# Layer 0 of a CIN tower: four tiles per chunk in three rounded passes, with GpSimd making the rest parts

## The diff under test

The first tile of items 0 (its only one), 3, 5 and 7 is computed as three rounded passes: VectorE rounds the product to zh, GpSimd subtracts to get zl in front of its folds, and TensorE multiplies w0h by zh, w0l by zh and w0h by zl. In the chunk that the first chunk prepares, the items aren't split, and of the next one item 0 isn't. The parts w0h and w0l of the four weight tiles are made at the start by ScalarE and VectorE. The ring z is gone: the product is written over xs in place, and a slot is reloaded once TensorE has used it. The hidden layers of the top network lie in g_sb instead of z.

```diff
@@ -72,6 +72,11 @@
 ITEM_AFTER = {1: 0, 6: 1, 11: 2, 16: 3, 22: 4, 29: 5, 37: 6, 44: 7, 51: 8}
+SPLIT_ITEMS = (0, 3, 5, 7)
+SPLIT_TILES = tuple(T0 - 1 if r == 0 else QT * (r - 1) for r in SPLIT_ITEMS)
+SPLITS = len(SPLIT_ITEMS)
+FIRST_FOLD_AFTER = {3: (1,), 7: (2,), 11: (3,)}
+FOLD_AFTER = {0: ((0, 3),), 3: (0,), 4: ((0, 5),), 7: ((0, 7), 1), 11: ((1, 0), 2), 15: (3,)}
 HB = GPQ // 2
 GF = FIELDS + 1
 HP = P // 2
...
@@ -156,7 +161,10 @@
         w2_sb = sb("w2_sb", [P, W2RING, W2F, H])
         xi = sb("xi", [P, 2, NC])
         xs = sb("xs", [P, ZRING, QT, NC])
-        z = sb("z", [P, ZRING, QT, NC])
+        zh = sb("zh", [P, NC], F32R)
+        zl = sb("zl", [P, NC], F32R)
+        w0h = sb("w0h", [P, SPLITS, H], F32R)
+        w0l = sb("w0l", [P, SPLITS, H], F32R)
         x1h = sb("x1h", [P, 2, NC], F32R)
         x1l = sb("x1l", [P, 2, NC], F32R)
         x0t_sb = sb("x0t_sb", [P, 2, 2, P])
...
@@ -175,6 +183,7 @@
         bias_sums = sb("bias_sums", [P, 3])
         ids_sb = acc[:, 0, 0:NCHUNK * GATHERS // H, :].rearrange("p n h -> p (n h)").bitcast(I32)
+        split_w0 = w0_sb[:, SPLIT_TILES[1]:T0:SPLIT_TILES[2] - SPLIT_TILES[1], :]
         w1_raw = g_sb[:, 0:FIELDS, :]
         w0b_sb = batch_sb[:].rearrange("p a b n -> p (a b n)")[:, 0:T0 * H]\
             .rearrange("p (t o) -> p t o", o=H)
...
@@ -184,9 +193,9 @@
         wt2_sb = flat[:, 3 * TOP1:3 * TOP1 + M1 * TOP2].rearrange("p (k m) -> p k m", m=TOP2)
         dense_sb = flat[0:DENSE, 3 * TOP1 + M1 * TOP2:3 * TOP1 + M1 * TOP2 + BATCH]
         wt1d_sb = xi[0:DENSE, 0, :]
-        zflat = z[:].rearrange("p a b n -> p (a b) n")
-        h1_sb = zflat[:, 0:M1, :]
-        h2_sb = zflat[:, M1:M1 + M2, :]
+        gflat = g_sb[:].rearrange("p f b -> p (f b)")[:, 0:(M1 + M2) * BATCH].rearrange("p (m b) -> p m b", b=BATCH)
+        h1_sb = gflat[:, 0:M1, :]
+        h2_sb = gflat[:, M1:M1 + M2, :]
         y_sb = acc[0:1, 0, 0:BATCH // H, :].rearrange("p n h -> p (n h)")
         w2_rest = batch_sb[:].rearrange("p a b n -> p (a b n)")[:, 0:(W2P - W2RING) * W2F * H]\
...
@@ -282,7 +295,10 @@
         half_ps = [acc0[:, 0:HALF], g_ps[:, 0:HALF]]
         xs_half = xs[:].rearrange("p a b n -> p a (b n)").rearrange("p a (t n) -> p a t n", n=HALF)
-        z_half = z[:].rearrange("p a b n -> p a (b n)").rearrange("p a (t n) -> p a t n", n=HALF)
+
+        def split_count(g, c, r):
+
+            return at(g, c, SPLITS, SPLIT_ITEMS.index(r) - SPLITS)
         def slot_gathers(s, uses):
...
@@ -337,7 +353,7 @@
                     sp.wait_ge(x0_stored[s], 64 * g + 64 * (c // GC + 1))
                     load_xi(s, c % 2)
                 for r in items:
-                    sp.wait_ge(z_ready, at(g, c, ITEMS, r - ZRING + 1 + EXTRA))
+                    sp.wait_ge(z_used, at(g, c, ITEMS, r - ZRING + 1 + EXTRA))
                     load_xs(s, r)
             def load_half(m):
...
@@ -349,7 +365,7 @@
                 for k in range(m * HALF_ITEMS, (m + 1) * HALF_ITEMS):
                     tiles = half_tiles(k)
                     if k >= ZRING:
-                        sp.wait_ge(z_ready, k - ZRING + 1)
+                        sp.wait_ge(z_used, k - ZRING + 1)
                     for s2 in range(2):
                         first = x0_first[m][T0 * s2 + tiles[0]:T0 * s2 + tiles[0] + FIELDS, :]
                         src = bass.AP(first.tensor, first.offset, [[HALF, FIELDS], [1, len(tiles) * HALF]])
...
@@ -379,7 +395,7 @@
             run_chunks(sp, chunk)
-            sp.wait_ge(z_ready, ITEMS * NCHUNK + EXTRA)
+            sp.wait_ge(z_used, ITEMS * NCHUNK + EXTRA)
             sp.dma_start(wt1_sb, wt1[0:3 * H, :].rearrange("(k p) m -> p k m", p=H)).then_inc(top_loaded, 16)
             sp.dma_start(wt1d_sb, wt1[3 * H:3 * H + DENSE, :]).then_inc(top_loaded, 16)
             sp.dma_start(wt2_sb, wt2.rearrange("(k p) m -> p k m", p=P)).then_inc(top_loaded, 16)
...
@@ -392,6 +408,12 @@
         def _(pool):
             pool.wait_ge(rows_ready, 1)
+            def make_zl(g, c, r):
+
+                pool.wait_ge(zh_ready, split_count(g, c, r))
+                nc.gpsimd.tensor_tensor(zl[:], xs[:, r % ZRING, 0, :], zh[:].bitcast(F32), ALU.subtract)\
+                    .then_inc(zl_ready, 1)
+
             def gather(chunk, copies, s, first=False, fold_after={}, fold=None):
                 nc.gpsimd.tensor_copy(rows_chunk[:, s, :], rows_sb[:, bass.ds(GATHERS * chunk, GATHERS)])\
                     .then_inc(rows_copied, 1)
...
@@ -403,8 +425,8 @@
                         out=xg[:, s, j * DIM:(j + 1) * DIM], out_offset=None, in_=table,
                         in_offset=bass.IndirectOffsetOnAxis(ap=rows_chunk[:, s, j:j + 1], axis=0))\
                         .then_inc(gathered_first if first and j < HALF_GATHERS else gathered[s], 16)
-                    if j in fold_after:
-                        fold(fold_after[j])
+                    for q in fold_after.get(j, ()):
+                        fold(q)
             def fold(g, c, q):
...
@@ -435,11 +457,15 @@
                         pool.wait_ge(x0t_done, at(g, c, 1, 0))
                         pool.wait_ge(x0_stored[s], 64 * g + 64 * ((c + AHEAD) // GC))
                     gather(GC * g + c + AHEAD, GC * g + c + AHEAD + 1, s,
-                           fold_after={3: 1, 7: 2, 11: 3} if k == 0 else {3: 0, 7: 1, 11: 2, 15: 3},
-                           fold=lambda q: fold(g, c, q))
+                           fold_after=FIRST_FOLD_AFTER if k == 0 else FOLD_AFTER,
+                           fold=lambda q: fold(g, c, q) if isinstance(q, int) else make_zl(g, c + q[0], q[1]))
                 else:
-                    for q in range(NQ):
-                        fold(g, c, q)
+                    for after in FOLD_AFTER.values():
+                        for q in after:
+                            if isinstance(q, int):
+                                fold(g, c, q)
+                            elif k + 1 + q[0] < NCHUNK:
+                                make_zl(g, c + q[0], q[1])
             run_chunks(pool, chunk)
...
@@ -487,6 +513,8 @@
             act.wait_ge(x0t_first_done, 1)
             nc.scalar.activation(x0t_sb[:, 0, 0, :], x0t_ps, ACT.Copy).then_inc(x0t_first_ready, 1)
+            act.wait_ge(w0_ready, 1)
+            nc.scalar.activation(w0h[:], split_w0, ACT.Copy).then_inc(w0h_ready, 1)
             make_half_x1(0, x1_first_ready)
             make_w1h(W1P // 2)
             act.wait_ge(x0t_done, 1)
...
@@ -610,11 +638,9 @@
                     dve.wait_ge(xi_loaded[0], 32)
                 s = HALF_RING[k]
                 dve.wait_ge(xs_loaded[s], 32 * (HALF_RING[:k].count(s) + 1))
-                if k >= ZRING:
-                    dve.wait_ge(z_used, k - ZRING + 1)
                 tiles = len(half_tiles(k))
                 m = k // HALF_ITEMS
-                nc.vector.tensor_tensor(z_half[:, s, 0:tiles, :],
+                nc.vector.tensor_tensor(xs_half[:, s, 0:tiles, :],
                                         xi[:, 0, m * HALF:(m + 1) * HALF].unsqueeze(1).to_broadcast([P, tiles, HALF]),
                                         xs_half[:, s, 0:tiles, :], ALU.mult).then_inc(z_ready, 1)
...
@@ -637,11 +663,16 @@
                 per = ITEMS // ZRING
                 extra = HALF_RING.count(r % ZRING) - per
                 dve.wait_ge(xs_loaded[r % ZRING], at(g, c, 32 * per, 32 * (per + r // ZRING + 1 + extra)))
-                dve.wait_ge(z_used, at(g, c, ITEMS, ITEMS + r - ZRING + 1 + EXTRA))
                 tiles = len(item_tiles(r))
-                nc.vector.tensor_tensor(z[:, r % ZRING, 0:tiles, :],
+                nc.vector.tensor_tensor(xs[:, r % ZRING, 0:tiles, :],
                                         xi[:, par, :].unsqueeze(1).to_broadcast([P, tiles, NC]),
                                         xs[:, r % ZRING, 0:tiles, :], ALU.mult).then_inc(z_ready, 1)
+                if split and r in SPLIT_ITEMS:
+
+                    used = max([s + 1 for s in SPLIT_ITEMS if s < r], default=max(SPLIT_ITEMS) + 1 - ITEMS)
+                    dve.wait_ge(z_used, at(g, c, ITEMS, ITEMS + used + EXTRA))
+                    dve.wait_ge(z_ready, at(g, c, ITEMS, ITEMS + r + 1 + EXTRA))
+                    nc.vector.tensor_copy(zh[:], xs[:, r % ZRING, 0, :]).then_inc(zh_ready, 1)
             def split_x1(g, c):
...
@@ -659,6 +690,8 @@
                 make_w1l(p)
             for k in range(HALF_ITEMS):
                 make_half_item(k)
+            dve.wait_ge(w0h_ready, 1)
+            nc.vector.tensor_tensor(w0l[:], split_w0, w0h[:].bitcast(F32), ALU.subtract).then_inc(w0l_ready, 1)
             split_half_x1(0, x1_first_ready, x1_first_split, x1_first_summed)
             make_w1l(W1P // 2)
             make_half_item(HALF_ITEMS)
...
@@ -717,7 +750,7 @@
                         make_half_item(FIRST_MAKE_HALF_AFTER[j])
                     if k == 0:
                         for r in FIRST_MAKE_ITEM_AFTER.get(j, ()):
```

(33 more changed lines are left out.)

## The computation

```python
BATCH, FIELDS, DIM = 512, 64, 16                # embeddings gathered from 64 tables
e = stack([tbl_f[ids[:, f]] for f in range(64)], axis=1)          # (512, 64, 16) f32
x = e
for W, b in ((W0, b0), (W1, b1), (W2, b2)):     # W0 (128, 64*64), W1 and W2 (128, 128*64)
    z = einsum('bhd,bfd->bhfd', x, e).reshape(512, h * 64, 16)
    x = einsum('oc,bcd->bod', W, z) + b[None, :, None]
    outs.append(x.sum(axis=2))
y = relu(relu([outs, dense] @ W_top1 + b_top1) @ W_top2 + b_top2) @ W_top3   # (512, 1)
```

## The kernel as it stood

| | |
|---|---|
| time, median of 3 | 1135.32 us (1134.02 to 1140.88) |
| the profiled execution: its time, its span | 1141.91 us, 1140.1 us |
| TensorE matmul busy | 1098.9 us (96%) |
| TensorE weight loads | 767.0 us (67%) |
| VectorE | 855.8 us (75%) |
| ScalarE | 904.8 us (79%) |
| GpSimd | 683.7 us (60%) |
| granted TensorE clock, mean | 0.996 |
| share of the DMA engines, queue of the loads and stores of x0 (q1) | 28.9% |
| load of xs, 256 KB, from issue to landing, median | 3.9 us |

### Its profile

The page is one execution under the profiler, slowest core; times in us unless marked ns, Lnnn a source line. Parts: engine busy times, 40 slices in busy tenths (PEclk is TensorE's granted clock), DMA queues, the critical chain, the costliest instruction groups (busy, mean ns, idle before and its releaser), DMA issues. The chain is left out here.

```text
span 1140.1 us, 17525 instructions
## 1 busy us (share of the span) xinstructions
PE 1098.9 (96%) x4518; PEld 767.0 (67%) x4518; DVE 855.8 (75%) x1508; ACT 904.8 (79%) x3242; POOL 683.7 (60%) x612
## 2 busy tenths in 40 slices
PE   1899999999999999999999999999999999999999
PEld 0675576676767767666667867666676876666746
DVE  3596989788885678888786577888787577878950
ACT  1586788888986689898988589888888678889942
POOL 7888988876675447768584365858676422333320
PEclk9999999999999999999999999999999999999989
DMA  6736333324334333333334523333343523312020
GB/s 224 196 93 154 96 89 80 90 70 102 99 101 125 101 86 77 86 78 89 89 102 108 141 76 87 76 86 77 86 113 85 164 61 84 83 29 86 1 110 1
DMA packets 53496, 107.82 MB, mean 95 GB/s; under 512 B 11505, under 2 KB 25201, under 8 KB 52498
## 3 DMA queue, kind: packets, MB, share of 16 engines
q1 hardware_dynamic: 36994, 87.71, 28.9%
q10 hardware_dynamic: 8208, 16.86, 4.7%
q0 software_dynamic: 8192, 2.11, 2.0%
HBM read 102.44 MB, written 4.20 MB: 94 GB/s over the span
## 5 line engine op out<-in xcount | busy, mean ns | idle before, releaser
L532 ACT ACTIVATE batch_sb<-y_act_ps,x0t_sb 128x128 f32<-128x128 f32 x3040 | 814.9, 437 | 145.6 <-PE y_act_ps L869 140.4
L416 POOL TENSOR_TENSOR acc<-acc 128x768 f32<-128x768 f32 (+2 forms) x192 | 247.1, 1287 | 332.6 <-DVE acc L736 290.8
L709 DVE SCALAR_TENSOR_TENSOR batch_sb<-y_dve_ps,x0t_sb,batch_sb 128x128 f32<-128x128 f32 x1024 | 286.9, 342 | 193.7 <-PE y_dve_ps L869 188.4
L402 POOL DMA_INDIRECT xg<-in_table,rows_chunk x256 | 337.8, 1319 | 71.2 <-issue 64.1
L865 PE MATMUL y_act_ps<-w1h,x1h 128*128 128x512 f32 x768 | 350.2, 456 | 7.4 <-DVE x1l L651 3.4
L869 PE MATMUL y_act_ps<-w1h,x1l 128*128 128x512 f32 x768 | 301.7, 393 | 0.0
L867 PE MATMUL y_act_ps<-w1l,x1h 128*128 128x512 f32 x768 | 300.4, 391 | 0.0
L772 PE MATMUL acc<-z,w_sb 128*128 128x512 f32 x510 | 241.5, 593 | 1.9 <-DVE z L642 1.9
L736 DVE TENSOR_TENSOR acc<-acc,batch_sb 128x1536 f32<-128x1536 f32 x120 | 213.4, 1778 | 7.4 <-ACT batch_sb L532 0.6
L865 PEld LDWEIGHTS y_act_ps<-w1h,x1h 128*128 128x128 f32 x768 | 144.5, 188 | 77.4 <-ACT batch_sb L532 27.6
L867 PEld LDWEIGHTS y_act_ps<-w1l,x1h 128*128 128x128 f32 x768 | 144.8, 189 | 47.7 <-issue 24.0
(11 more groups left out here) (82 smaller groups left out, 628.4 us busy)
## 6 DMA issues: line engine op xcount, KB each, us to landing
xs<-x_scratch SPq DMA_DIRECT2D x256, 256.0 KB, 3.9
w_sb<-in_w ACTq DMA_DIRECT2D x52, 256.0 KB, 3.9
g_sb<-in_w SPq DMA_DIRECT2D x2, 2048.0 KB, 11.3
xg<-in_table,rows_chunk POOLq DMA_INDIRECT x256, 5.5
x_scratch<-xg SPq DMA_DIRECT2D x64, 64.0 KB
xi<-x_scratch SPq DMA_DIRECT2D x30, 128.0 KB, 2.8
xs<-x_scratch SPq DMA_DIRECT2D x30, 128.0 KB, 2.8
batch_sb<-in_w ACTq DMA_DIRECT2D x3, 1024.0 KB, 6.9
```

The source lines that it names most:

```text
L402: nc.gpsimd.indirect_dma_start(out=xg[:, s, j * DIM:(j + 1) * DIM], out_offset=None, in_=table, in_offset=bass.IndirectOffsetOnAxis(ap=row ...
L416: nc.gpsimd.tensor_tensor(acc[:, par, 0:width, :], acc[:, par, 0:width, :], acc[:, par, width:2 * width, :], ALU.add).then_inc(folded, 1)
L532: last = nc.scalar.activation(batch_sb[:, b, i, n * H:(n + 1) * H], y_act_ps[i][:, n * H:(n + 1) * H], ACT.Copy, scale=scale_of(par, q, f))
L709: last = nc.vector.scalar_tensor_tensor(out=slot, in0=y_dve_ps[j % 2][:, n * H:(n + 1) * H], scalar=scale_of(par, q, f), in1=slot, op0=ALU ...
```

## A guess before measuring

TensorE was taken to bound the kernel where the change acts, busy 67.96 of 68 us. 1135.3 - 9.7 (55 split tiles) + 3 (start and stalls) = 1128.6 us; predicted 1128.5 us, 8 in 10 between 1123 and 1137.

## On the chip

Slower: a run takes 2.3% more time than it did.

The changed kernel took 1161.6 us (median of 4, 1157.64 to 1168.49) against 1135.08 us before (median of 4): a ratio of 1.023, 95% interval 1.0202 to 1.0258. It is slower, 24.6 us above the upper end of the predicted range.

The account below looks back on a forecast made before the run.

Parts of the forecast that it names:

- some 5 us before TensorE reads it: On GpSimd: it has room for four subtractions per chunk, so each rest part lands some 5 us before TensorE's use.
- the bound: GpSimd's subtraction for one rest part: at most about 1.8 us, 7 us per chunk of 63 us.
- The price of a tile on TensorE: On TensorE: 0.86 us per fp32 tile, about 0.68 us as three rounded passes; 0.18 us saved, 9.7 us for 55 tiles.
- The loss at the start: First chunk: loads wait for TensorE's use of the slot; first unit about 2 us later, plus 1 us for stalls.
- VectorE's share: On VectorE: four added 128x512 copies per chunk, estimated at 2 us together from its stage share.
- The folds slip by a few us, which nothing waits for: On GpSimd: the added subtractions delay the folds by a few us, and nothing waits for them.
- The strongest other side: GpSimd falls behind or holds VectorE's adds; TensorE waits about 1 us per chunk; 1142 us, no chance of its own given.

## Review

### Why the prediction was wrong

**The main cause:** GpSimd brings the rest part too late, and TensorE, which has no slack, stands still for it: the pass that reads the rest part starts 27.6 us late in sum, in 14 places of 55. With nothing changed but that VectorE makes the rest part, no start is late and the time is 1128.95 us instead of 1161.6.

**The step that failed** is the one that read GpSimd's room from its busy share and let each rest part land "some 5 us before TensorE reads it". It summed work (at most 1.8 us per rest part, in an engine with 46.85 of 68 us used) and took it that GpSimd keeps up with its queue. The runs showed this in its place:
- **The queue.** The subtraction for the fourth item of a chunk (item 3) stands behind the last fold of the chunk before and a gather, the one for item 5 behind a fold and a gather. In all 14 late places GpSimd began the subtraction 3.6 us or more after VectorE's rounded part zh was there. In the chunk from 532 us it was 4.4 us at item 3, and 3.6 us at item 5:
```profile
558.39 1.13 DVE L675 CAST zh<-xs 128x512 fp32r<-128x512 f32 x1
...
563.13 1.95 POOL L414 TENSOR_TENSOR zl<-xs,zh 128x512 fp32r<-128x512 f32 x1
```
TensorE wanted item 3's result 5.3 us after zh, and item 5's 3.4 us after it. With an idle GpSimd and 1.27 us for a subtraction the results would have come 4.0 and 2.1 us early: "some 5 us" was too much, and the folds in front took 7.0 and 5.5 us.
- **The work.** The rest part took 2.10 us in the mean, from 1.27 to 2.91, above the bound. Work on GpSimd rose by 174 us over the kernel, of which the 55 rest parts are 115; the gathers grew from 1.32 to 1.46 us each (35 us in all). The bound came from one instruction of 128 columns at 0.46 us, an undisturbed one; in the trace of before the means at that width were already 0.55 to 0.65 us.
- **The other engine.** In 21 of the 55 places GpSimd is there first and is released by zh, and then it meets the instruction that VectorE runs next; these subtractions take 2.71 to 2.91 us. The trace of after:
```profile
571.05 0.43 DVE L675 CAST zh<-xs 128x512 fp32r<-128x512 f32 x1
571.39 1.75 DVE L769 TENSOR_TENSOR acc<-acc,batch_sb 128x1536 f32<-128x1536 f32 x1
```
```profile
571.56 2.72 POOL L414 TENSOR_TENSOR zl<-xs,zh 128x512 fp32r<-128x512 f32 x1 [1.36 <-DVE zh L675]
```
It starts 0.17 us after VectorE's add and ends 1.14 us behind it, which is about its undisturbed length of 1.27 us. The Trainium skill, "SBUF — State Buffer", section "Who interferes with whom", says that a VectorE instruction with two SBUF inputs contends with a GpSimd instruction that reads SBUF, and that the one issued first holds the shared interface to its end. By that rule this add, whose inputs both lie in SBUF, blocks the subtraction whole; the trace agrees. But none of these 21 made TensorE wait. The subtractions of the 14 late places took 1.27 to 1.95 us, and had each taken 1.27, the late starts would be some 7 us less, an estimate; how much GpSimd came late because VectorE held up its folds is not shown.

That it is GpSimd's load and not its waiting in order was shown by cutting the subtraction to 64 columns, the rest left uncomputed: GpSimd waited 105 us for zh instead of 69, late starts fell from 27.6 to 6.0 us, and the time was 1135.66 us. Moving the rest parts behind more gathers, two more at item 3, gave 39.6 us of late starts, all at item 3, and 1185.07 us, so the place in the queue counts as well.

**The clock added to it**, which the prediction didn't price. Behind some of the waits the granted clock halves (to 1.2 from 2.4 GHz): it averages 0.92 from 128 to 196 us and 0.97 in three more stages, and a rounded pass then takes 0.43 us from start to start instead of 0.23. Four such stretches (10.2 and three times 3.4 us, less 4 us of waiting in the longest) have 16.4 us of TensorE's work in them, which at full clock would take half as long, so I put this at 8 us of the profiled execution, an estimate. With VectorE making the rest part none of the four is there. The profiled execution is the longest of its four (1168.49 us, clock 0.987); the others, at 0.990 to 0.993, lost less to the clock.

**The price of a tile on TensorE held.** I had forecast 0.18 us saved per split tile. By starts, an item of two fp32 tiles adds 1.72 us between two units and one with a split tile that comes in time 1.55; a single tile adds 0.86 and split 0.68. That is 0.17 to 0.18 us, between 9 and 10 us for 55 tiles. The kernel with VectorE's rest parts is 7.6 us faster than the one with no tile split (1128.95 against 1136.59 us), somewhat less than that. Its 1128.95 us is what was forecast for GpSimd (1128.5): what the forecast had wrong is how the rest part gets to TensorE. That the two agree to half a microsecond is in part luck, as the loss at the start was set too high.

**The loss at the start** was forecast as 2 us at the first unit, plus 1 us. In the traces the first unit of layer 1 came 2.8 us later, and a stretch at half clock behind it added 1.5. But with the new buffers and no tile split the time was 1136.59 us against 1135.61 before, within noise (ratio 0.9996). In the traces part of the loss came back at the seam of the first two chunks, where TensorE in the kernel before itself stood still 3.17 us for x1l (the rest of x1h); that other executions have the same stop is not shown. This term was too large, harmlessly.

**VectorE's share** was put at 2 us per chunk for four copies. They took 0.66 us each, 2.6 us, and a product of two tiles took 1.55 us in the mean instead of 1.32. Little came of it: TensorE waited 2.9 us for such products over the whole kernel, against 1.9 before.

**"The folds slip by a few us, which nothing waits for"** held: none of TensorE's waits of over 0.3 us is for x2t, the folds' result.

**The strongest other side** in the prediction was that GpSimd falls behind in its order and TensorE waits 1 us per chunk, for 1142 us. That is the right mechanism at half its size: it was 2.0 us per chunk (27.6 over 14) and the clock.

What stays open: the one late start of 6 to 7 us at about 141 us is there at either width of the subtraction, after a stretch from 57 us in which GpSimd is busy throughout with gathers and folds. What lengthens single gathers from 0.94 to between 2 and 5 us was not tried apart. Between the traces with the rest part on GpSimd and on VectorE lie 39.0 us from the first whole-chunk x1h, the rounded result of layer 0, to the last (948.0 and 909.0); some 3 of them are neither late starts nor the clock, and are not put down to anything.

### What to carry to other kernels

When a fresh product is put on the path of a full engine, ask for the time from its release to its use on the engine that makes it: what stands ahead of it in that queue, what its releaser runs next, and whether the two disturb each other. A busy share of 60 to 70% did not tell it here. The same subtraction took 0.75 us on the busier VectorE, right behind the value that it needs, and was never late; on the idler GpSimd it took 2.1 us in the mean, and the kernel was 33 us slower (1161.6 against 1128.95 us).

### What the runs showed of the hardware

- A GpSimd subtraction that starts within an fp32 VectorE add of two SBUF tiles ends only after it. Of 512 columns, 35 of 55 started so, and all ended 1.12 to 1.16 us behind the add; of 64 columns 36, and all ended 0.18 us behind it. 64 columns took 0.32 us alone and 1.76 us beside an add of 1.75 us, and 512 columns 1.27 us alone and 2.72 us. Beside VectorE's scalar_tensor_tensor, whose first input is in PSUM, six of 512 columns took 1.29 to 1.31 us. It goes the other way too: five multiplies of two SBUF tiles that ran beside a 512-column subtraction took 2.91 us instead of 1.21; VectorE's rounding copy of 128x512 takes 0.43 us, and 1.11 to 1.13 us where it meets GpSimd's folds (542.78 and 558.39 us). The scalar_tensor_tensor took 0.34 us in the mean before and after.
- The granted clock halved behind some waits of TensorE of 2 us, and not behind others. The stretch from 223 to 229 us of the changed kernel has one wait of 2.07 us and a mean granted clock of 0.72, that from 288 to 294 us a wait of 1.75 us and a clock of 1.00:
```profile
223.00:229.00 6.00, 3.93 (x11) 2.02 (x10) 4.05 (x7) 1.81 (x8) 5.44 (x4) 0.72 0.11 12
...
288.00:294.00 6.00, 4.25 (x18) 2.39 (x17) 4.72 (x7) 3.63 (x15) 5.52 (x4) 1.00 0.12 19
```
  The first had another wait of 0.43 us 15 us before it, the second hadn't; but a like pair at 549.8 and 565.1 us (0.43 and 2.10 us) left the clock whole, and so did a wait of 2.60 us at 111.7 us in the kernel with no tile split. What decides is not shown.
